# Self attention of a fused transformer kernel: projections, output and values laid over other quads, and the norm made a group earlier

## The diff under test

The norm of group g+1 is made two groups ahead of its use: in group g's front slot, with the second group's norm ahead of the first quad. Its masked inputs come at quads 0 and 2 of the front instead of 4 and 5. The four projections, formerly one per quad at quads 6 to 9, are each cut into the halves of the two experts, one half per quad at quads 2 to 9. The two halves of the output, both at quad 5, go to quads 10 and 11, and the residual adds to 11 and 12. The values go from quads 11 to 14 to quads 12 to 15. The masking of the context of a group's first batch is put off by three quads, except in the first group. The first work of cross attention moves up by three to four quads of the last group. No product is added or left out.

```diff
+            self.post_at = {(u + 1) * self.unit - 1 + VALUE + put_off(u): u for u in range(self.units)}
...
-                m = n - VALUE
-                if m >= 0 and (m + 1) % self.unit == 0:
-                    self.wait(eng, "ctx_ready", m + 1)
-                    self.post(eng, m // self.unit)
+                if n in self.post_at:
+                    self.wait(eng, "ctx_ready", (self.post_at[n] + 1) * self.unit)
+                    self.post(eng, self.post_at[n])
...
-                            lambda q: q % 2 == 0, post, spread_head)
+                            lambda q: q % 2 == 0, post, spread_head, put_off=lambda u: 3 if u and u % GROUP == 0 else 0)
...
-            def project(eng, g, i, half):
+            def project(eng, g, i, half, e):
...
-                product(eng, bank[6 + half], [(w_qk[:, e, c, col:col + P], xe[:, e, c, :])
-                                              for e in range(2) for c in range(FC)]).then_inc(s["proj_ready"].sem, 1)
+                for c in range(FC):
+                    mm = eng.matmul(bank[6 + half], w_qk[:, e, c, col:col + P], xe[:, e, c, :], start=e == 0 and c == 0,
+                                    stop=e == 1 and c == FC - 1)
+                if e:
+                    mm.then_inc(s["proj_ready"].sem, 1)
...
+            def following(g):
+
+                return (norm, g + 1) if g + 1 < GROUPS else (next_norm, 0)
...
             def output(eng, g, m):
                 if m == 0:
                     eng.wait_ge(s["back_out"].sem, s["back_out"].upto(g, GROUP))
...
             def pe_front(eng, g, at, slot):
-                if (at, slot) == (2, 0):
-                    mean(eng, g)
-                elif slot == 0:
-                    if 6 <= at < 10:
-                        project(eng, g, (at - 6) // 2, (at - 6) % 2)
-                    elif 11 <= at < 15:
-                        values(eng, g, at - 11)
+                if slot == 0:
+                    if at == 2 and g:
+                        mean(eng, g)
+                    if 2 <= at < 10:
+                        project(eng, g, (at - 2) // 4, (at - 2) // 2 % 2, at % 2)
+                    elif at >= 12:
+                        values(eng, g, at - 12)
...
             def pe_back(eng, g, at, slot):
-                if at == 5 and slot in (0, 2):
-                    output(eng, g, slot // 2)
+                if at in (10, 11) and slot == 0:
+                    output(eng, g, at - 10)
...
+            def scaled(eng, g):
+                for ready in (s["xv_ready"], s["xl_ready"]):
+                    eng.wait_ge(ready.sem, ready.upto(g, 1))
+                of, n = following(g)
+                of.scaled(eng, n)
+
             def dve_front(eng, g, at, slot):
...
+                elif (at, slot) == (3, 1) and g:
+                    scaled(eng, g)
+                elif at in (4, 6, 8, 10) and slot == 1:
+                    rotated(eng, g, (at - 4) // 4, (at - 4) // 2 % 2)
+                elif at in (6, 10) and slot == 2:
+                    combined(eng, g, (at - 6) // 4)
+                elif at in (7, 11) and slot == 2:
+                    split.rest(eng, g, (at - 7) // 4)
+                elif at in (9, 13) and slot == 0:
+                    split.low(eng, g, (at - 9) // 4)
+                if at in (13, 15) and slot == 0:
+                    take_values(eng, g, at - 13)
...
             def dve_back(eng, g, at, slot):
-                if at in (5, 6) and slot == 2:
-                    add(eng, g, at - 5)
+                if at in (11, 12) and slot == 0:
+                    add(eng, g, at - 11)
...
             def pool_front(eng, g, at, slot):
-                if at in (4, 5) and slot == 0 and g:
+                if at in (0, 2) and slot == 0 and g:
                     norm.there(eng, g)
...
-                if (at, slot) == (2, 0):
-                    mean(eng, GROUPS, next_norm, 0)
-                elif (at, slot) == (7, 0):
-                    eng.wait_ge(s["x_done"].sem, s["x_done"].upto(GROUPS - 2, FC))
+                if (at, slot) == (3, 0):
+                    for out_of in (s["v_out_a"], s["v_out_d"]):
+                        eng.wait_ge(out_of.sem, out_of.upto(GROUPS - 1, GROUP // 2))
                     weights_there(eng, 1)
                     cross_front.project(eng, 0)
-                elif (at, slot) == (10, 0):
+                elif (at, slot) == (6, 0):
                     cross_front.values(eng, 0)
...
-                    first_front(eng, act_front, start=AFTER_NORM)
+                    first_front(eng, act_front)
+                    came(eng, "x_rest")
+                    norm.square(eng, 1)
+                    norm.inverse_root(eng, 1)
...
-                    first_front(eng, dve_front, start=AFTER_NORM)
+                    first_front(eng, dve_front)
+                    norm.summed(eng, 1)
+                    scaled(eng, 0)
...
-                    first_front(eng, pe_front, start=6 + 2)
+                    first_front(eng, pe_front, start=6)
+                    mean(eng, 0)
```

More of the change, by code:

```diff
@@ L362, in persistent, with __init__ @@
     class Attention:
-        def __init__(self, own, score, mask, value, unit, place, first, post, head, together=1, warm=0):
+        def __init__(self, own, score, mask, value, unit, place, first, post, head, together=1, put_off=lambda u: 0, warm=0):
             self.score, self.mask, self.value, self.post = score, mask, value, post
@@ L747, in self_attention @@
             att = Attention(own, score, lambda g, b: causal[:], lambda g, b, q, h: val(g, b)[:, q, h, :], HEADS // QUAD, place,
-                            lambda q: q % 2 == 0, post, spread_head)
-            def project(eng, g, i, half):
+                            lambda q: q % 2 == 0, post, spread_head, put_off=lambda u: 3 if u and u % GROUP == 0 else 0)
+            def project(eng, g, i, half, e):
                 if i == 0 and half == 0:
[L753 to L760, removed]
+                    ready = s[("xv_ready", "xl_ready")[e]]
+                    eng.wait_ge(ready.sem, ready.upto(g, 1))
+                if e == 0 and i == 0 and g:
+                    out_of = s[("v_out_d", "v_out_a")[half]]
+                    eng.wait_ge(out_of.sem, out_of.upto(g - 1, GROUP // 2))
+                    if half:
+                        ready, n = (norm, g + 1) if g + 1 < GROUPS else (next_norm, 0)
+                        eng.wait_ge(ready.dev_ready.sem, ready.dev_ready.upto(n, 1))
+                if e == 0 and i == 1:
                     eng.wait_ge(s["rot_part"].sem, s["rot_part"].upto(g, 2 * half + 2))
                 col = (2 * i + half) * P
-                product(eng, bank[6 + half], [(w_qk[:, e, c, col:col + P], xe[:, e, c, :])
-                                              for e in range(2) for c in range(FC)]).then_inc(s["proj_ready"].sem, 1)
+                for c in range(FC):
[3 more added lines that the diff above has]
+                    mm.then_inc(s["proj_ready"].sem, 1)
             def on_act(b):
@@ L772, in values @@
                     eng.wait_ge(s["rot_part"].sem, s["rot_part"].upto(g, 6 + 2 * b))
+                    if g >= 2:
+                        eng.wait_ge(s["x_done"].sem, s["x_done"].upto(g - 2, b + 1))
                 else:
@@ L778, in values, with mean @@
                     .then_inc(s["v_ready"].sem, 1)
[L780 to L783, removed]
+            def following(g):
+                return (norm, g + 1) if g + 1 < GROUPS else (next_norm, 0)
+            def mean(eng, g):
+                eng.wait_ge(s["v_out_a"].sem, s["v_out_a"].upto(g if g == 0 else g - 1, GROUP // 2))
+                of, n = following(g)
+                of.tensor(eng, n)
             def output(eng, g, m):
@@ L787, in output @@
                     eng.wait_ge(s["back_out"].sem, s["back_out"].upto(g, GROUP))
[L788 to L795, removed]
+                if g + 2 < GROUPS:
+                    eng.wait_ge(s["rot_part"].sem, s["rot_part"].upto(g + 2, 6 + 2 * m))
+                elif g + 2 == GROUPS:
+                    eng.wait_ge(s["cross_taken"].sem, s["cross_taken"].upto(0, 2))
+                    eng.wait_ge(s["cross_v_out"].sem, s["cross_v_out"].upto(0, QUAD))
+                else:
+                    eng.wait_ge(s["x_done"].sem, s["x_done"].upto(g - 1, m + 1))
                 product(eng, bank[6 + m], [(w_dense[:, e, c, m * P:(m + 1) * P], mixed[:, e, c, :])
@@ L859, in add @@
                 eng.tensor_tensor(xs, xs, bank[6 + m], ALU.add).then_inc(s["x_done"].sem, 1)
-            def dve_front(eng, g, at, slot):
[L862 to L878, removed]
+            def scaled(eng, g):
+                for ready in (s["xv_ready"], s["xl_ready"]):
+                    eng.wait_ge(ready.sem, ready.upto(g, 1))
+                of, n = following(g)
+                of.scaled(eng, n)
@@ new lines, in dve_front @@
+            def dve_front(eng, g, at, slot):
+                if (at, slot) == (1, 1) and g:
```

(50 more changed lines are left out.)

## What the kernel has to compute

```python
vm = expert_mask(token_type_ids)[..., None]
x = rms_norm(hidden_states, ln_in_w)
mixed = jnp.where(vm, x @ v_qkv, x @ l_qkv)
q, k, v = jnp.split(mixed, 3, axis=-1)               # 16 heads of 16
q, k = apply_rotary(q, k, position_ids, l)
ctx = sdpa(q, k, v, causal=True)
attn_out = jnp.where(vm, ctx @ v_dense, ctx @ l_dense)
hidden_states = residual + attn_out
ci = rms_norm(hidden_states, ln_post_cross_w)        # the cross attention begins
```

## Where the time went without the edit

| what | value |
|---|---|
| median of 3 runs | 1254.28 us (1252.04 to 1257.71) |
| profiled execution's own time | 1261.22 us |
| its span in the profile | 1259.6 us |
| TensorE matmul, busy | 1054.8 us (84%) |
| VectorE, busy | 690.1 us (55%) |
| ScalarE, busy | 621.1 us (49%) |
| GpSimd, busy | 341.3 us (27%) |
| mean granted TensorE clock | 0.937 |

### One profiled run, no edit

The page is one execution under the profiler, slowest core; times in us unless marked ns, Lnnn a source line. Parts: engine busy times, 40 slices in busy tenths (PEclk is TensorE's granted clock), DMA queues, the critical chain, the costliest instruction groups (busy, mean ns, idle before and its releaser), DMA issues. The chain is left out here.

```text
span 1259.6 us, 18513 instructions
## 1 busy us (share of the span) xinstructions
PE 1054.8 (84%) x5899; PEld 669.5 (53%) x5920; DVE 690.1 (55%) x2068; ACT 621.1 (49%) x2048; POOL 341.3 (27%) x282
## 2 busy tenths in 40 slices
PE   3577877777788887999998989998997879987985
PEld 1334454444345444788886345545545547765663
DVE  2557484757478776746543265546446623533564
ACT  1245354445477666443432264535435446644775
POOL 4033333234444346511010141312314230002210
PEclk9778898988889988999999999999999989998998
DMA  5303030212422102000002000000000000000001
GB/s 205 100 1 101 1 98 4 69 33 52 146 60 59 52 1 101 1 1 0 0 1 68 14 3 9 2 1 9 1 1 1 2 21 1 1 21 34 1 18 50
DMA packets 32746, 42.32 MB, mean 34 GB/s; under 512 B 2576, under 2 KB 27792, under 8 KB 32528
## 3 DMA queue, kind: packets, MB, share of 16 engines
q1 hardware_dynamic: 31808, 40.38, 10.1%
q10 hardware_dynamic: 848, 0.83, 0.2%
HBM read 20.23 MB, written 2.10 MB: 18 GB/s over the span
## 5 line engine op out<-in xcount | busy, mean ns | idle before, releaser
L469 POOL TENSOR_TENSOR p<-p,recip 128x512 f32<-128x512 f32 x192 | 207.7, 1082 | 499.3 <-DVE recip L498 499.0
L459 ACT ACTIVATE p<-masked,nmax 128x128 f32<-128x128 f32 x512 | 198.8, 389 | 236.3 <-DVE nmax L485 235.3
L510 DVE COPY pt<-pair 128x512 f32<-128x512 f32 x192 | 131.0, 683 | 127.8 <-PE pair L442 126.9
L442 PE MATMUL pair<-ident,p 128*128 128x128 f32 x768 | 125.3, 291 | 0.7 <-POOL p L469 0.7
L459 ACT ACTIVATE p<-pair,nmax 128x128 f32<-128x128 f32 x256 | 90.9, 375 | 61.4 <-DVE nmax L491 55.3
L442 PEld LDWEIGHTS pair<-ident,p 128*128 128x128 f32 x768 | 93.8, 148 | 49.9 <-issue 35.5
L359 PE MATMUL pair<-xe,w_part 128*128 128x512 f32 x480 | 116.4, 393 | 2.5 <-DVE hid L1335 2.2
L359 PE MATMUL pair<-hid_part,w_part 128*128 128x512 f32 x456 | 115.3, 390 | 3.2 <-DVE x_t L1831 2.3
L359 PEld LDWEIGHTS pair<-xe,w_part 128*128 128x128 f32 x480 | 89.9, 188 | 23.8 <-DVE hid L1335 3.2
L359 PEld LDWEIGHTS pair<-hid_part,w_part 128*128 128x128 f32 x456 | 85.2, 188 | 22.8 <-issue 5.2
L459 ACT ACTIVATION_READ_ACCUMULATOR p<-masked,nmax 128x1 f32 x512 | 95.7, 187 | 0.0
(11 more groups left out here) (209 smaller groups left out, 1808.6 us busy)
## 6 DMA issues: line engine op xcount, KB each, us to landing
q_stack<-parts SPq DMA_DIRECT2D x36, 128.0 KB
k_stack<-parts SPq DMA_DIRECT2D x36, 128.0 KB
weights_b<-parts SPq DMA_DIRECT2D x36, 128.0 KB
weights_a<-parts SPq DMA_DIRECT2D x24, 128.0 KB
context<-in_ctx SPq DMA_DIRECT2D x8, 256.0 KB, 4.4
weights_a<-in_w SPq DMA_DIRECT2D x2, 1024.0 KB, 7.0
out_x<-x_t SPq DMA_DIRECT2D x4, 512.0 KB, 3.1
x_t<-in_x SPq DMA_DIRECT2D x1, 1536.0 KB, 11.7
```

What stands on the lines that cost most here:

```text
L442: mm = eng.transpose(t_pair[:, m % 2, h * SEQ:(h + 1) * SEQ], self.p[:, m % (TURN + 1), h, :], ident[:])
L459: e = eng.activation(self.p[:, n % (TURN + 1), h, :], src, ACT.Exp, bias=self.nmax[:, n % 2, h:h + 1], scale=scale, accum_out=self.sums[:, ...
L469: eng.tensor_tensor(self.p[:, m % (TURN + 1)], self.p[:, m % (TURN + 1)], self.recip[:, m % (TURN + 1)].unsqueeze(2).to_broadcast([P, QUAD ...
L510: eng.tensor_copy(self.pt[:, m % self.depth].rearrange("p h k -> p (h k)"), t_pair[:, m % 2, :]).then_inc(s["pt_ready"].sem, 1)
```

## Forecast, written ahead of the run

No engine is full, TensorE nearest; different engines limit parts of a group in turn. Savings of 5 us in each of three groups and 3 in the last, 18, less the norm's 3 to 4, net about 15: 1239 us, range 1218 to 1258.

## On the chip

Change in run time: -3.4%.

The kernel after took 1212.71 us in the median of four runs (1205.99 to 1215.0), beside 1253.82 us of the kernel before: 41 us less, a ratio of 0.9659 with a 95% interval from 0.9612 to 0.9707. The forecast was 15 us less, and its range ended at 1218 us, 5 us above the measured time.

A forecast was written before the change was run, and what follows sets the result against it.

The forecast's parts named there:

- The direction: Whole kernel: faster 0.70, same 0.15, slower 0.15, as TensorE's extra work would lie beside softmax work in nearly every quad.
- half of the idle time in one stretch: Self attention, 59.10 us stretch with 49.19 of TensorE work: of at most 9.9 us, about 5 saved in each of three groups.
- the five quads that the forecast gave 28.2 us: Second five quads of a group, with the previous group's output and this front's projections: 28.20 us, TensorE busy for 25.69.
- The floor: Same self attention stretch: unless the clock rises, it can't go below its 49.19 us of TensorE work.
- The wait for the stacks, 3.49 us, which was to stay: First scores of a group: still wait for its stacks, the key's last part being made no earlier; 3.49 us, perhaps slightly less.
- The norm ahead of the first quad, 3 to 4 us: Start of self attention: second group's norm now precedes the first quad, scaling alone 2.17 us, estimated cost 3 to 4 us.
- The masked inputs, now just ahead of the projections, which were feared to cost 4 to 6 us per group: Group's first and third quads: GpSimd's inputs, with output holding VectorE, cost 4 to 6 us per group, giving 1258; slower 0.15.
- ScalarE as the pace of the cheap quads: Cheap quads of a group: ScalarE sets their pace, yet works only 5.96 us in the second five quads.

## Review

### Why the forecast had the direction and missed the size

**The main cause.** In the second group of the kernel before, TensorE was busy for 31.4 of the 33.9 us of quads 5 to 9, where the output projection of the group before and this front's projections stood, and for only 14.6 of the 23.0 us of quads 10 to 15. Moved to quads 10 and 11, the output runs in that pause, and those quads last no longer than before (23.1 us with the output moved alone). What it frees earlier is gained in full only if the projections, next in TensorE's queue, find their input ready. In the kernel before GpSimd masked that input too late for that, and the output's own time hid it. With the output alone moved the kernel took 1249.3 us instead of 1254.49 beside it, and TensorE stood still for 6.02 us before the first projection; with the norm and the masked input alone made earlier it took 1249.77 us instead of 1253.38, since TensorE was still busy with the output there, after waiting 3.21 us for the output's input, the masked context. With both it took 1222.42 us, TensorE was busy through all of quads 5 to 9, and these took 21.1 us. Spreading the projections over quads 3 to 9, with rotation and splits, brought the last 10 us (1212.71 us): quads 5 to 9 took 15.3 us, and the first five quads, which took in a part of the projections, 18.1 instead of 14.4. The halving added nothing: whole projections at every second quad took 1210.86 us.

The Trainium skill states the order in "TensorE: Matmul & The Clock Gate", section "Step-by-step: what each phase is for": only weight loads are pulled ahead, "The MATMULs themselves stay in program order". The traces agree: in none of the rows around these waits does a score's product pass the waiting one, also not in the 6.02 us with the output moved alone.

**The direction was right, for the reason given.** The forecast said that TensorE's work is unevenly laid and would lie better beside softmax work in nearly every quad. That is what happened. The sum made of it was wrong.

**The step that failed: half of the idle time in one stretch.** The forecast took 59.1 us as nearly a group, found 9.9 us of idle TensorE in it, and counted on about half, 5 us, in each of three groups. The half had no row behind it. In the second group 10.5 of 14.3 us of idle time went, and 5.3 us of busy time with them: 15.8 us. The profiles give 10.8, 15.8 and 16.1 us in the first three groups, where 15 us in all were forecast, and 5.7 us in the last, where 3 were. The stretch was also cut short: a middle group took 69.8 us from its first masked score to the next one's, and the five quads that the forecast gave 28.2 us took 33.9. So the stretch didn't hold the wait for the stacks, 4.4 of that group's 14.3 us of idle time.

**The floor.** Unless the clock rises, the forecast said, a stretch can't go below TensorE's busy time in it. The clock rose, from 0.89 to 0.97 in the second group, and that group's 55.48 us of busy time were no floor: the kernel after does it in 54.0 us, with 50.19 us busy. The output's first half alone took 6.71 us before and 3.60 after. The sum put this term at nothing without a reason.

**The wait for the stacks, 3.49 us, which was to stay.** The stacks are the split queries and keys that the next group's scores read. TensorE's wait before the next group's first scores was 4.4 us at the end of the second group, and went. That the queries are split earlier isn't the reason, since with their splits put back the wait was 0.4 us. It was 0.6 and 1.1 us in the two other kernels looked at that have the output at quads 10 and 11 and the projections at quads 6 to 9, and 4.4 and 5.1 us in the two that keep the output at quad 5 and have no idle products. Quads 10 to 15 took 22.5 to 23.7 us in all four of them, so moving the output filled the wait with work and didn't bring the stacks sooner. In the kernel after these quads took 20.5 us, and 22.2 with the queries' splits put back into them, so that further shortening came with the splits.

**The norm ahead of the first quad, 3 to 4 us.** The first masked score came at 56.4 to 59.1 us in the three kernels without it and at 57.7 to 62.7 us in the six with it, one profile each: 2.5 us later in the mean. The term is about right, and no larger than the scatter of this start.

**The masked inputs, now just ahead of the projections, which were feared to cost 4 to 6 us per group.** The danger was seen with the wrong sign: in the kernel after TensorE waited for them for 0.8 us in the third group, and in the second no such wait shows. It was in the kernel before that they came too late. Its first group, which has no output to hide it, showed this in the trace: TensorE stood for 5.25 us without a named releaser, and GpSimd ended the second masked input at 74.58 + 2.12 = 76.70 us, 0.1 us before TensorE went on.

```profile
76.80 5.25 PE L352 MATMUL pair<-xe,weights_a 128*128 128x512 f32 x8 [5.25 <-issue]
```

```profile
74.58 2.12 POOL L911 TENSOR_TENSOR xe<-norm_xn,expert 128x1024 f32<-128x1024 f32 x1
```

The forecast made no use of that row. Followed up, it would have named what the output hid in the other groups.

**ScalarE as the pace of the cheap quads.** That reading was wrong, though nothing in the sum hung on it: in the 13.90 us of the first five quads VectorE was busy for 12.76 us, ScalarE for 10.83.

**The clock's share stays open.** Of the 15.8 us of the second group 5.3 are busy time that fell while the clock rose, but no run took the clock's rise away from the kernel after. Idle products, whose results nobody reads, put into the pauses of the kernel before, brought the stage's clock from 0.86 to 0.93, and the time stayed (ratio 1.0014), but they held the output back by 1.5 and 3.1 us in the middle groups, about as much as its first half gained. In the kernel after, where TensorE limits the middle groups (the same products cost 21 us there), a lower clock is expected to cost; that was not tried.

### What to carry to other kernels

Read an engine's busy time stretch by stretch, with stretches cut where the work changes: moving work from a stretch that the engine fills to one where it stands still is worth up to the whole of the moved work, and not a share of the average idle time. Before a change takes work or a wait out of an engine's queue, look for what stands behind it in the same queue and would be waited for next, above all inputs that another engine finishes at about the same time; a group without the moved work may already show that wait. The order was worth more than the size of the pieces here, as whole and halved projections took the same time. And idle products that keep the clock up take their own time in the queue: whether they end behind the input that the engine waits for must be read from the trace before their run is called a test of the clock.

### What the hardware showed beside that

The same 48 idle products per group cost the kernel before nothing (1254.9 us beside 1253.51), whose TensorE stood still for 14.3 us of its second group, while they cost the kernel after, with 3.8 us of standing still, 21 us. In the kernel before the clock paid for a part of them: ahead of the output's first half they brought it from 6.71 us, after 3.41 us of standing still, to 3.60 us.

VectorE's small sum of the norm (128x512, two inputs from SBUF) took 1.67 us in the second group of the kernel after, where it ran beside a masked product of GpSimd, and 0.66 us in that of the kernel before, where it didn't; it ended at 115.51 us, 0.55 us after GpSimd's product ended (112.83 + 2.13 us), as if it had been held until then. The third group shows the same, 0.54 us. In the kernel before the sum came first, at 126.06 us, and a division of GpSimd that began 0.17 us later took 1.39 us, beside 1.04 us of the one after it. TensorE's wait of 3.0 us for this sum is the longest one left in that group. The Trainium skill, "SBUF — State Buffer", section "SBUF: two separate sides", says that VectorE with two SBUF inputs and a GpSimd instruction that reads SBUF share a pair of ports, which the one that starts first holds for a whole instruction. These rows agree with that.
